# Expert stage: a drain behind the last matmul raises TensorE's semaphores

**Profile.** The page is one execution under the profiler, slowest core; times in us unless marked ns, Lnnn a source line. Parts: engine busy times, 40 slices in busy tenths (PEclk is TensorE's granted clock), DMA queues, the critical chain, the costliest instruction groups (busy, mean ns, idle before and its releaser), DMA issues. The chain is left out here.

```text
span 694.8 us, 21501 instructions
## 1 busy us (share of the span) xinstructions
PE 606.7 (87%) x8705; PEld 425.3 (61%) x8717; DVE 573.8 (83%) x1115; ACT 533.5 (77%) x848; POOL 261.1 (38%) x422
## 2 busy tenths in 40 slices
PE   4899789999999999877997799999999997569681
PEld 2677446666666667755774466666666676447570
DVE  5998778998899889899987778988888888877572
ACT  4698878898889899766888788988888886365451
POOL 4344434333333331004676233333333310555554
PEclk9999999999999999999999999999999999879996
DMA  5941389989998987121222979888989862228111
GB/s 167 292 125 30 63 167 169 174 152 183 170 170 156 179 167 150 61 64 47 68 70 78 182 142 164 155 163 159 164 155 163 158 130 92 77 77 298 64 57 40
DMA packets 60664, 92.87 MB, mean 134 GB/s; under 512 B 7057, under 2 KB 29844, under 8 KB 60566
## 3 DMA queue, kind: packets, MB, share of 16 engines
q0 software_dynamic: 35088, 66.13, 49.6%
q1 hardware_dynamic: 24902, 25.37, 12.7%
q10 hardware_dynamic: 576, 0.00, 0.0%
HBM read 15.87 MB, written 14.66 MB: 44 GB/s over the span
## 5 line engine op out<-in xcount | busy, mean ns | idle before, releaser
L693 ACT ACTIVATE e_f<-banks,nbias,c_ 128x1024 f32<-128x1024 f32 x172 | 200.4, 1201 | 46.9 <-PE banks L1571 33.2
L1571 PE MATMUL banks<-qk_T 128*128 128x512 f16 (+1 forms) x1024 | 217.0, 384 | 12.3 <-ACT qk_T L631 4.8
L1615 PE MATMUL banks<-v_mm,e_l 128*128 128x65 f16 x2048 | 204.1, 194 | 0.0
L1615 PEld LDWEIGHTS banks<-v_mm,e_l 128*128 128x128 f16 x2048 | 187.2, 98 | 0.0
L1123 DVE TENSOR_TENSOR e_l<-e_f,e_h 128x1024 f16<-128x1024 f32 x100 | 120.9, 1229 | 21.3 <-DMA e_h<-e_f 14.5
L1613 PE MATMUL banks<-v_mm,e_h 128*128 128x65 f16 x1184 | 118.4, 195 | 1.3 <-DVE e_l L1123 0.7
L1614 PE MATMUL banks<-v_lo,e_h 128*128 128x64 f16 x1184 | 118.3, 192 | 0.0
L1613 PEld LDWEIGHTS banks<-v_mm,e_h 128*128 128x128 f16 x1184 | 108.4, 98 | 13.9 <-issue 2.5
L1614 PEld LDWEIGHTS banks<-v_lo,e_h 128*128 128x128 f16 x1184 | 107.8, 99 | 10.1 <-issue 0.6
L1571 PEld LDWEIGHTS banks<-qk_T 128*128 128x128 f16 (+1 forms) x1024 | 51.2, 96 | 102.4 <-issue 61.8
L693 ACT ACTIVATE x_all<-banks,nbias,c_ 128x1024 f32<-128x1024 f32 x84 | 98.7, 1200 | 6.4 <-DVE e_l L1123 5.9
(11 more groups left out here) (294 smaller groups left out, 1239.6 us busy)
## 6 DMA issues: line engine op xcount, KB each, us to landing
e_h<-e_f POOLq DMA_DIRECT2D x86, 256.0 KB, 4.0
e_x<-e_f POOLq DMA_DIRECT2D x62, 256.0 KB, 3.8
e_h<-x_all POOLq DMA_DIRECT2D x42, 256.0 KB, 4.2
e_x<-x_all POOLq DMA_DIRECT2D x30, 256.0 KB, 4.7
x_all<-x SPq DMA_DIRECT2D x12, 512.0 KB, 4.1
rows_d<-e_x SPq DMA_DIRECT2D x1, 5180.0 KB, 24.4
qk_T<-rows_d SPq DMA_DIRECT2D x20, 259.0 KB, 6.8
qk_T<-qk_T SPq DMA_DIRECT2D x16, 256.0 KB, 4.0
```

What stands on the lines that cost most here:

```text
L693: act.activation(whole[s % ALL % NEF], ps_S[s % ALL % 3], ACT.Exp, bias=bias_of(h, k // NT), scale=CESC).then_inc(s_E, 1)
L1571: return pe.matmul(ps_S[s % ALL % 3][:, c * BANK:(c + 1) * BANK], k_T[rows, 1 - c if cross else c, h * N + j * P:h * N + (j + 1) * P], q_T ...
L1615: ins = pe.matmul(o, low[s % ALL % NLO][:, at], v[:, 0:DH + 1], start=False, stop=j == NT - 1, skip_group_check=True)
```

**Old kernel.**

| what | value |
|---|---|
| median of 3 runs | 693.76 us (693.54 to 694.87) |
| profiled execution: its time, its span | 696.68 us, 694.8 us |
| TensorE busy (PE) | 606.7 us, 87% |
| VectorE busy (DVE) | 573.8 us, 83% |
| ScalarE busy (ACT) | 533.5 us, 77% |
| GpSimd busy (POOL) | 261.1 us, 38% |
| mean granted clock | 0.969 |

**Task.**

```python
# attention part, with its own layernorms, and q and k normalised per head
h   = attention(layernorm(layernorm(x)), w_q, w_k, w_v) @ w_o.T + b_o
x   = x + layernorm(h)
# expert part: each token goes to the one expert with the largest gate score
scores     = einsum('bsh,eh->bse', layernorm(x), gate_w)
onehot     = one_hot(argmax(scores, axis=-1), 8)
expert_out = einsum('bsf,egf->bseg', layernorm(x), expert_w)
ffn        = layernorm(x) + einsum('bseg,bse->bsg', expert_out, onehot)
out        = x + layernorm(ffn)
```

**Modification.** Instead of carrying the semaphore increment on the last transpose of a pair, and on the last matmul of each page's products, TensorE executes a drain instruction behind it, and that drain carries the increment. The values and the waits stay as they are. These are 20 drains behind transposes and 39 behind products.

```diff
                 for k in range(KH):
                     for t in range(2):
-                        ins = pe.transpose(ps_TX[q % 2][:, k, t, :], rt[q][:, t, k * P:(k + 1) * P], ident[:, :])
-                ins.then_inc(s_TX, 1)
+                        pe.transpose(ps_TX[q % 2][:, k, t, :], rt[q][:, t, k * P:(k + 1) * P], ident[:, :])
+                pe.drain().then_inc(s_TX, 1)
...
                     products(ps_U[q % NU][:, t, :], [(a[:, k, at:at + P], e[:, k, bass.ds(w, D)])
-                                                     for a, e in ((y_h, we_h), (y_l, we_h), (y_h, we_l)) for k in range(KH)]).then_inc(s_U, 1)
+                                                     for a, e in ((y_h, we_h), (y_l, we_h), (y_h, we_l)) for k in range(KH)])
+                    pe.drain().then_inc(s_U, 1)
```

**Forecast.** It took TensorE's 2.31 us a pair plus gaps from late semaphores as the bound; drains make 3.1 us a pair, 46.5 us against 49.4, cheaper drains more. Taking 4 us off gave 690 us, most likely 683 to 701 us.

**Outcome.** Change in run time: +1.3%.

| | kernel before | with the drains |
|---|---|---|
| median | 693.88 us (691.31 to 695.46, 10 runs) | 702.22 us (698.68 to 706.38, 10 runs) |
| ratio | | 1.0126, 95% interval 1.0094 to 1.0159 |
| profiled execution: time, span | 696.68 us, 694.8 us | 701.63 us, 699.8 us |
| products of pair 0 begin | 616.49 us | 613.59 us |
| products of pair 4 begin | 632.33 us | 632.01 us |

A forecast was written before the change was run, and what follows sets the result against it.

The forecast's parts named there:

- TensorE bounds the stage at 2.31 us a pair, and gaps cost 14.7 us of 49.4: Pairs 4 to 19: TensorE needs 2.31 us a pair, 34.7 us for 15; the rest of 49.4 us, 14.7, is gaps.
- Semaphores that ride on matmuls arrive late, and a drain would raise them in time: Pairs 4 to 19: late TensorE semaphores cause the gaps; if drains end the lateness, 46.5 us against 49.4, 3 us less.
- A drain costs 0.26 us, 0.8 us a pair: On TensorE's path: matmul tail about 0.16 us plus unhidden weight load about 0.1 us, three drains a pair.
- Nothing else is added: Expert stage: the change adds only three drains to a pair, giving 2.31 + 0.8 = 3.1 us a pair.
- Before pair 4 the drains hide beside VectorE's work: Start of the expert stage, before pair 4: the added drains are hidden by VectorE's work.
- The strongest way to the other side: Pairs 4 to 19: drains wait as long, gaps stay, about half of 12 us added, about 700 us; slower given 0.40.

**Why the prediction failed.**

The main cause of the loss: every drain makes TensorE stand until its last matmul is through and then start anew, 0.35 to 0.56 us each time, three times for a pair of pages. That took a pair from 2.30 to 3.61 us, and though the gaps of the kernel before are gone, the 15 pairs from 4 to 19 took 56.0 us instead of 49.4. Another 2.6 us came before pair 4. The drains put in place with the increments left on the matmuls gave the same ratio as the change (1.0129 and 1.0126), so the loss has nothing to do with who raises the semaphore.

Point by point:

- **TensorE bounds the stage at 2.31 us a pair, and gaps cost 14.7 us of 49.4.** Right in size: with GpSimd's scatters replaced by plain stores the same 15 pairs took 34.4 us and the kernel 672.84 us. But not all of it is waiting: after the gap ahead of pair 13 the granted clock fell to 0.50 for about 3 us, which is about 1.6 of the 14.7 us.
- **Semaphores that ride on matmuls arrive late, and a drain would raise them in time.** The first half is right: in the kernel before, three increments came at 660.16, 660.24 and 660.31 us for matmuls that ended at 655.48, 656.19 and 657.07 by the model, so they were held and let go together; the first came at least 1.4 us after its work was over. The second half is wrong: what holds them holds a drain as well. With drains behind the products alone, one drain between two pages of a pair left TensorE idle 1.67 us instead of 0.22, and with drains behind the transposes alone one held TensorE for 2.02 us instead of 0.56. The kernel with all the drains has no gaps since it is slow, not since the drain carries the increment: eight filler matmuls a pair instead of two, with no drain, brought the same pace (3.6 us a pair), no gap either, and 700.2 us.
- **A drain costs 0.26 us, 0.8 us a pair.** This is the step that turned the forecast round. It measured 0.40, 0.35 and 0.56 us, 1.31 us a pair. The estimate was the tail of one matmul, 0.16 us, and a weight load of 0.1 us. Both show in the trace, the second as 0.50 us for the first two matmuls of a page instead of 0.40. What the sum put at nothing is the time between the end of the last matmul and the start of the next: 0.22 us behind the first page, 0.08 behind the second and 0.33 behind the transposes, 0.63 us a pair. In it TensorE does what it had done ahead before: behind the first page of pair 9 the drain ends at 651.86 us, the register operation for the next page's weights comes at 651.97 and its weight load at 652.06; in the kernel before that operation came 0.7 us ahead of the page's first matmul. With 1.31 us in the sum, 15 x 3.62 = 54.3 us, which is already 4.9 us more than before, the sum would have said slower.
- **Nothing else is added.** Missed: the reads of the experts' offsets into registers, hidden before, cost 0.7, 0.6 and 1.1 us at pairs 8, 12 and 16. With them, and a last step that is 1.1 us shorter since no transposes stand before the one-page pair, the 54.3 us become 55.7 of the 56.0 us measured.
- **Before pair 4 the drains hide beside VectorE's work.** Wrong. Pair 4 did begin at 632.01 instead of 632.33 us, but this execution was 2.9 us ahead at pair 0, and 2.5 us of that stood there before the first drain. From pair 0 to pair 4 it took 18.4 us instead of 15.8. The two other kernels with all the drains took 20.0 us (increments left on the matmuls) and 19.5 us (plain stores); with drains behind the transposes alone it was 15.7 us, with plain stores and no drain 15.9 us.
- **The strongest way to the other side was that the gaps stay and the drains come on top, about 700 us.** The kernel landed near that number (702.22 us), but by luck, on another path: the gaps went, and the drains' price was larger than all of them. Its premise, that a drain has to wait as well, did show in the two kernels with fewer drains.

The account, then. The drains' full price is 23.4 us, measured as 696.21 against 672.84 us with plain stores in place of GpSimd's scatters, where no gap exists that could give something back. With the scatters the kernel before loses 14.7 us of the 15 pairs to gaps and the low clock behind them; the drains take the place of that time, and only the rest of their price shows, 8.3 us. The kernels with fewer drains agree: drains behind the transposes only, or behind the products only, took 696.51 and 695.72 us, ratios 1.0028 and 1.0013. Their pairs without a gap take 2.9 and 3.0 us, and part of that added work comes off the gaps.

The Trainium skill, "TensorE: Matmul & The Clock Gate", section "Step-by-step: what each phase is for", says that the drain of one matmul is normally covered by the fill of the next, so that only an isolated matmul pays for it. The trace agrees: matmuls in a stream start 0.12 us apart though a record is 0.28 us long, and with a drain behind a page's last matmul these 0.16 us of tail are bare each time. By the constant of its section "Single matmul latency", 166 ns, one would have priced a drain at an estimate of about 0.2 us; the 0.35 to 0.56 us measured are about two to three times that, and the measurement decides. That TensorE's end times in a profile are modelled and not observed is stated by the Trainium skill in "Perfetto Trace Analysis", section "Tensor Engine Instruction (MATMUL, LD_WEIGHTS)"; here it showed as records that end up to 4.6 us ahead of the increment that ScalarE waits for, though with plain stores the two agree within 0.02 us.

What stays open is how GpSimd's scatters hold TensorE's increments and drains, and whether the matmuls' work is late too. The run without them took away three things at once: GpSimd's descriptor work, the indirect transfers, and GpSimd's place at the end of each pair. Which of them does it wasn't tried apart.

**What to carry to other kernels.**

An explicit drain on TensorE isn't a cheap place for a semaphore: price it from the start-to-start distance it stretches (here 0.35 to 0.56 us), not from a matmul's tail alone, and count what it stops TensorE from running ahead of, such as a register read. When an engine waits for TensorE long past the end in the profile, compare the distances of the increments with those of the matmuls that carry them: three increments within 0.15 us for ends 1.6 us apart can't each have come as its work ended. A drain doesn't get round such a hold. Before reading a step as "the same" from when it begins, take off how far the execution was ahead already: here a lead of 2.9 us by chance hid 2.6 us of cost. And where a stage has gaps that another engine causes, added work takes the gaps' place first, so its price shows in full only once they are gone; here taking out GpSimd's scatters was worth 21 us.

**What the runs showed of the hardware.**

- With a run of indirect scatters on GpSimd, TensorE's increments came up to 4.6 us after its records end (654.77 to 659.38 us), again and again, several together 0.08 us apart; with plain stores from SyncE all came within 0.02 us. A drain is held as well, by up to 1.5 us. The clock doesn't explain it: the granted clock was 1.00 from 632 to 661 us, the full level of 2.4 GHz, and the first two of these delays lie in that stretch.
- After TensorE had been idle for most of 657.1 to 660.9 us, the granted clock fell to 0.50 (1.2 GHz) at about 662 us and came back at about 665, so a gap costs more than its own length: pair 14 took 3.55 us without a gap.
- Over the pace without a gap, the 15 pairs lost 15.0 us at 2.3 us a pair, 9.5 us at 2.73 and nothing to late increments at 3.6; the averages with the scatters were 3.29 us at a pace of 2.31 us, 3.34 at 2.73, 3.26 at 2.89 and 3.45 at 3.03. That 3.3 us is a limit isn't shown.
- A read of the experts' offsets into TensorE's registers is recorded with 0.60 us. It costs nothing where TensorE runs ahead to it and 0.6 to 1.1 us behind a drain.
- The end of the kernel is long with scatters: 13.1 us from the start of the last pair to the end of the span, 5.2 us with plain stores.
